# A decoder layer whose attention, norm and feed-forward tails go one tile of 128 tokens at a time

### What is the reference?

```python
def attn(x, w_attn, w_proj):              # 16 heads of 16; one key and one value head for all
    qkv = x @ w_attn
    q = qkv[..., :256] in heads; k = qkv[..., 256:272]; v = qkv[..., 272:]
    att = einsum('bhqd,bkd->bhqk', q, k) / 4, causal mask
    return softmax(att) @ v, heads joined, @ w_proj

def xattn(x, ctx, Wq, Wkv, Wproj, q_gamma, k_gamma):
    q = rmsnorm(x @ Wq in heads) * q_gamma
    k, v = ctx @ Wkv in heads; k = rmsnorm(k) * k_gamma
    return softmax(q @ k^T / 4) @ v, heads joined, @ Wproj

def ffn(x, weights, scale, bias):
    w = (weights >= 0) * 2 - 1
    return clip((x @ w^T) * scale + bias, -100, 100)

x = layernorm(x + attn(x, ...))           # layernorm: (x - mean) / sqrt(var + 1e-5)
x = layernorm(x + xattn(x, ctx, ...))
x = layernorm(x + ffn(x, ...))            # x, ctx: (16, 256, 256) fp32
```

### What was edited?

From `t2` on, every step of the tails (`t2`, `t3`, `x1T`, `x2T`, `ffn` on TensorE, their copies on ScalarE, sums, statistics, norms, bias and clip on VectorE, the inverse roots on GpSimd) is split into two, one for each tile of 128 tokens, with signals of their own. Each half takes a bank turn of its own, so a round has 55 turns of the ring of four in place of 48. The `q` projection still takes both tiles at once. `ORDER` is replaced on all five engines, with other lags, and the number of keep-busy products (dummy matmuls without an effect on the output) at the start is raised by two each in two places; for the last batch `x2T` has 16 of them ahead of the first tile and 2 ahead of the second.

```diff
--- before.py
+++ after.py
@@ -29,7 +29,7 @@
 CLIP = 100.0
 MASKED = -1e30
 
-LOAD_WAIT, START_WAIT, MAX_WAIT, ROWS_WAIT, NORM_WAIT, COPY_WAIT = 8, 10, 4, 11, 16, 2
+LOAD_WAIT, START_WAIT, MAX_WAIT, ROWS_WAIT, NORM_WAIT, COPY_WAIT = 10, 12, 4, 11, 16, 2
...
@@ -48,32 +48,36 @@
 
 ORDER = {
     "SP": """
-loadC@3 mX@5 weights:0@3 loadR@3 loadX weights:1@3 kXstack:0@4 kXstack:1@4 qXstack:0@4 kXstack:2@4 qXstack:1@4
-qXstack:2@4 mS@2 store@7 qSstack:0@1 qSstack:1@1 qSstack:2@1
+kXstack:0@5 kXstack:1@5 qXstack:0@5 qXstack:1@5 qXstack:2@5 weights:1@4 mS@3 kXstack:2@5 weights:0@3 loadR@3
+qSstack:0@2 qSstack:1@2 qSstack:2@2 mX@5 loadC@3 store@8 loadX
 """,
     "PE": """
-kv:0@4 maxX:0@5 maxX:1@5 qkS:0@3 t2X@6 maxX:2@5 qkS:1@3 maxX:3@5 maxX:4@5 qkS:2@3 maxX:5@5 qkS:3@3 qkS:4@3 maxX:6@5
-t3X@6 qkS:5@3 maxX:7@5 qkS:6@3 maxX:8@5 qkS:7@3 maxX:9@5 qkS:8@3 maxX:10@5 maxX:11@5 qkS:9@3 qkS:10@3 maxX:12@5
-qkS:11@3 kv:1@4 maxX:13@5 x1T@4 maxX:14@5 maxX:15@5 pvS:0@3 mX@5 q@4 pvS:1@3 vT@2 maxS:0@2 qkX:0@5 qkX:1@5 t1S:0@3
-qkX:2@5 t1S:1@3 qkX:3@5 maxS:1@2 qkX:4@5 qkX:5@5 maxS:2@2 kvS@1 qkX:6@5 maxS:3@2 qkX:7@5 maxS:4@2 qkX:8@5 t2S@3
-qkX:9@5 maxS:5@2 qkX:10@5 maxS:6@2 qkX:11@5 maxS:7@2 maxS:8@2 kX@4 qkX:12@5 maxS:9@2 qkX:13@5 maxS:10@2 qkX:14@5
-qkX:15@5 pvX:0@5 qX@4 t3S@3 mS@2 x2T@6 pvX:1@5 ffn@6 qS t1X:0@5 t1X:1@5
+kvS@1 mS@2 t3S:1@3 pvX:1@5 x2T:0@6 qS kv:0@3 t1X:0@5 ffn:0@6 t1X:1@5 qkS:0@2 qkS:1@2 t2X:0@5 maxX:0@4 qkS:2@2 maxX:1@4
+maxX:2@4 t2X:1@5 qkS:3@2 qkS:4@2 maxX:3@4 qkS:5@2 maxX:4@4 qkS:6@2 t3X:0@5 qkS:7@2 maxX:5@4 maxX:6@4 maxX:7@4 qkS:8@2
+maxX:8@4 qkS:9@2 t3X:1@5 x2T:1@6 kv:1@3 maxX:9@4 x1T:0@3 maxX:10@4 qkS:10@2 maxX:11@4 qkS:11@2 maxX:12@4 x1T:1@3
+maxX:13@4 pvS:0@2 maxX:14@4 maxX:15@4 q@3 mX@4 pvS:1@2 ffn:1@6 vT@1 maxS:0@1 t1S:0@2 maxS:1@1 maxS:2@1 qkX:0@4 qkX:1@4
+qkX:2@4 maxS:3@1 t2S:0@2 qkX:3@4 t1S:1@2 maxS:4@1 qkX:4@4 qkX:5@4 maxS:5@1 qkX:6@4 t3S:0@2 qkX:7@4 maxS:6@1 maxS:7@1
+qkX:8@4 maxS:8@1 qkX:9@4 maxS:9@1 qkX:10@4 qkX:11@4 kX@3 qkX:12@4 maxS:10@1 qkX:13@4 t2S:1@2 qkX:14@4 qkX:15@4 pvX:0@4
+qX@3
 """,
     "ACT": """
-expX:9@5 expX:10@5 expX:11@5 expX:12@5 kX@4 expX:13@5 kXMid@4 expX:14@5 qX@4 expX:15@5 otX:0@5 kHigh@1 mS@2 qXMid@4
-x2T@6 otX:1@5 qS kv:0@3 expS:0@2 t2X@5 expS:1@2 expS:2@2 expS:3@2 expS:4@2 expS:5@2 expS:6@2 expS:7@2 expS:8@2
-expS:9@2 qMid kMid@1 expS:10@2 kv:1@3 expS:11@2 x1T@3 kSq@3 mX@4 otS:0@2 q@3 qSq@3 otS:1@2 expX:0@4 vS@1 expX:1@4
-expX:2@4 expX:3@4 expX:4@4 expX:5@4 kvT expX:6@4 expX:7@4 expX:8@4 t2S@2
+expS:2@3 expS:3@3 t2X:1@6 expS:4@3 expS:5@3 expS:6@3 expS:7@3 expS:8@3 x2T:1@7 qMid@1 kv:1@4 x1T:0@4 expS:9@3
+expS:10@3 expS:11@3 x1T:1@4 otS:0@3 kSq@4 kMid@2 mX@5 q@4 qSq@4 otS:1@3 vS@2 expX:0@5 expX:1@5 expX:2@5 expX:3@5
+t2S:0@3 expX:4@5 expX:5@5 expX:6@5 expX:7@5 expX:8@5 expX:9@5 expX:10@5 expX:11@5 expX:12@5 kX@4 expX:13@5 kXMid@4
+expX:14@5 t2S:1@3 qX@4 expX:15@5 otX:0@5 qXMid@4 mS@2 kvT@1 kHigh@1 qS otX:1@5 x2T:0@6 kv:0@3 expS:0@2 t2X:0@5
+expS:1@2
 """,
     "DVE": """
-maxX:10@5 maxX:11@5 ln1@4 maxX:12@5 maxX:13@5 maxX:14@5 maxX:15@5 kSum@4 mX@5 kLow@2 stats2@6 qSum@4 maxS:0@2 aggr2@6
-t1S:0@3 setFfn@5 t1S:1@3 maxS:1@2 maxS:2@2 maxS:3@2 kN@4 maxS:4@2 maxS:5@2 maxS:6@2 maxS:7@2 setGamma@4 maxS:8@2
-fClip@7 maxS:9@2 kXRest@4 qN@4 maxS:10@2 fSum@7 ln2@6 stats3@7 aggr3@7 qXRest@4 kXLow@4 mS@2 kRest@1 ln3@7 qXLow@4
-sum1@3 stats1@3 aggr1@3 qLow@1 fBias@6 t1X:0@5 qRest t1X:1@5 maxX:0@4 maxX:1@4 maxX:2@4 maxX:3@4 maxX:4@4 maxX:5@4
-maxX:6@4 sum2@5 maxX:7@4 maxX:8@4 maxX:9@4
+sum1:1@3 qXLow@4 stats3:1@7 mS@2 kXLow@4 aggr3:1@7 ln3:0@7 kRest@1 stats1:1@3 aggr1:0@3 qRest setGamma@2 t1X:0@5
+aggr1:1@3 fBias:0@6 t1X:1@5 fClip:0@6 maxX:0@4 maxX:1@4 maxX:2@4 maxX:3@4 maxX:4@4 sum2:0@5 maxX:5@4 maxX:6@4 maxX:7@4
+stats2:0@5 sum2:1@5 maxX:8@4 ln1:0@3 ln1:1@3 aggr2:0@5 maxX:9@4 maxX:10@4 maxX:11@4 maxX:12@4 maxX:13@4 maxX:14@4
+maxX:15@4 kSum@3 setFfn@3 kLow@1 fSum:0@6 mX@4 stats2:1@5 ln3:1@7 aggr2:1@5 ln2:0@5 qSum@3 fBias:1@6 maxS:0@1 t1S:0@2
+maxS:1@1 maxS:2@1 maxS:3@1 maxS:4@1 t1S:1@2 maxS:5@1 sum1:0@2 maxS:6@1 kN@3 stats3:0@6 maxS:7@1 maxS:8@1 fClip:1@6
+aggr3:0@6 fSum:1@6 maxS:9@1 kXRest@3 qN@3 stats1:0@2 maxS:10@1 ln2:1@5 qLow qXRest@3
 """,
     "POOL": """
-rstd3@5 rstd1@1 vX:0@2 vX:1@2 mask:0 mask:1 mask:2 mask:3 mask:4 mask:5 rsK@1 rsQ@1 rstd2@3
+mask:5@1 rsK@2 rsQ@2 rstd2:1@4 rstd3:0@5 rstd1:0@1 vX:0@2 vX:1@2 rstd1:1@1 mask:0 mask:1 mask:2 rstd3:1@5 mask:3
+mask:4 rstd2:0@3
 """,
 }
...
+
+            def transpose_tile(step, t, b, src):
+                w = Use(step, t, b)
+                if w.n:
+                    pe.wait_ge(w.drained, w.n)
+                for c in range(DC):
+                    mm = pe.transpose(w[:, c * P:(c + 1) * P], src[:, t, c * P:(c + 1) * P], ident[:, :])
                 mm.then_inc(w.filled, 1)
 
             def project_tokens(step, k, b, srcT, weights, tile_at):
@@ -569,22 +582,21 @@
                 return step
 
             def t2(tag):
-                def step(b, k):
-                    for t in range(TT):
-                        source = Use("t1" + tag, t, b)
-                        pe.wait_ge(source.drained, source.n + 1)
-                    transpose_tokens("t2" + tag, b, on[tag])
+                def step(b, t):
+                    source = Use("t1" + tag, t, b)
+                    pe.wait_ge(source.drained, source.n + 1)
+                    transpose_tile("t2" + tag, t, b, on[tag])
                 return step
 
             def t3(tag, weights, loaded, n_loaded):
-                def step(b, k):
+                def step(b, t):
                     if b == 0:
                         pe.wait_ge(loaded, n_loaded)
                     if tag == "X" and b == B - 1:
                         keep_busy(COPY_WAIT)
-                    source = Use("t2" + tag, 0, b)
+                    source = Use("t2" + tag, t, b)
                     pe.wait_ge(source.drained, source.n + 1)
-                    project_tokens("t3" + tag, 0, b, onT[tag], weights, {0: 0, 1: D})
+                    project_tokens("t3" + tag, t, b, onT[tag], weights, {t: 0})
                 return step
 
...
-            def x1T_(b, k):
-                pe.wait_ge(signal["x1"], done(b, "x1"))
-                transpose_tokens("x1T", b, x1[b % 2])
+            def x1T_(b, t):
+                pe.wait_ge(signal["x1"], done(b, "x1", t + 1))
+                transpose_tile("x1T", t, b, x1[b % 2])
 
             def q_(b, k):
                 if b == 0:
                     pe.wait_ge(proj_in, 32)
-                source = Use("x1T", 0, b)
-                pe.wait_ge(source.drained, source.n + 1)
+                for t in range(TT):
+                    source = Use("x1T", t, b)
+                    pe.wait_ge(source.drained, source.n + 1)
                 project_tokens("q", 0, b, x1T, wqx, {0: 0, 1: D})
 
             def qX(b, k):
                 pe.wait_ge(signal["q_norm"], done(b, "q_norm"))
                 transpose_tokens("qX", b, normed["q"])
 
-            def x2T_(b, k):
+            def x2T_(b, t):
                 if b == B - 1:
-                    keep_busy(NORM_WAIT)
-                pe.wait_ge(signal["x2"], done(b, "x2"))
-                transpose_tokens("x2T", b, x2)
-
-            def ffn(b, k):
+                    keep_busy(NORM_WAIT if t == 0 else COPY_WAIT)
+                pe.wait_ge(signal["x2"], done(b, "x2", t + 1))
+                transpose_tile("x2T", t, b, x2)
+
+            def ffn(b, t):
                 if b == 0:
                     pe.wait_ge(ffn_set, 1)
                 if b == B - 1:
                     keep_busy(COPY_WAIT)
-                source = Use("x2T", 0, b)
+                source = Use("x2T", t, b)
                 pe.wait_ge(source.drained, source.n + 1)
-                project_tokens("ffn", 0, b, x2T, wfT, {0: 0, 1: D})
+                project_tokens("ffn", t, b, x2T, wfT, {t: 0})
...
-            def copy_out(step, dst, product):
-                def emit(b, k):
-                    if b >= 1:
-
-                        before = Use(product, 0, b - 1)
+            def copy_out(step, dst, product, parts):
+                def emit(b, t):
+                    if b >= 1:
+
+                        before = Use(product, min(t, parts - 1), b - 1)
                         act.wait_ge(before.filled, before.n + 1)
-                    w = Use(step, 0, b)
+                    w = Use(step, t, b)
                     act.wait_ge(w.filled, w.n + 1)
-                    act.activation(flat(dst), w[:, :], ACT.Copy).then_inc(w.drained, 1)
+                    act.activation(dst[:, :, t * P:(t + 1) * P], w[:, 0:D].rearrange("p (c q) -> p c q", c=DC),
+                                   ACT.Copy).then_inc(w.drained, 1)
                 return emit
...
-            def sum1_(b, k):
-                w = Use("t3S", 0, b)
+            def sum1_(b, t):
+                w = Use("t3S", t, b)
                 dve.wait_ge(w.filled, w.n + 1)
                 dve.wait_ge(signal["x_res"], done(b, "x_res"))
                 if b >= 1:
```

(134 more changed lines are left out.)

11 lines of the change are left out of this document (4 added, 7 removed), and 6 rows, old and new, of the table SIGNALS.

### What does the profiler show before the change?

One profiled execution on the slowest core, in us unless ns is written; L12 is line 12 of the kernel. 1 busy time (PEld: TensorE's weight loads), 2 busy tenths in 40 slices (PEclk: granted clock), 3 DMA queues, 4 the chain that ended last, 5 costly groups with the idle time before them and its releaser, 6 DMA issues. The chain is left out here.

```text
span 693.8 us, 16011 instructions
## 1 busy us (share of the span) xinstructions
PE 653.4 (94%) x5575; PEld 454.2 (65%) x5575; DVE 538.8 (78%) x1160; ACT 435.6 (63%) x849; POOL 336.4 (48%) x306
## 2 busy tenths in 40 slices
PE   7889799999999999999999999999999999987884
PEld 4455476776767677777767677777767676544452
DVE  2464788788988888898988888898989898684824
ACT  2436486758768585857677675858576776727050
POOL 4217372635547372736545473726455554617001
PEclk9899999999999999999999999999999999999999
DMA  5043333333322233333323223333323231312100
GB/s 159 12 143 92 93 94 94 93 94 85 102 71 71 82 90 106 93 108 93 101 81 93 71 75 92 93 109 94 108 78 93 78 99 42 93 31 69 41 17 31
DMA packets 64512, 58.33 MB, mean 84 GB/s; under 512 B 9136, under 2 KB 64176, under 8 KB 64432
## 3 DMA queue, kind: packets, MB, share of 16 engines
q1 hardware_dynamic: 64432, 57.31, 29.4%
HBM read 14.81 MB, written 4.19 MB: 27 GB/s over the span
## 5 line engine op out<-in xcount | busy, mean ns | idle before, releaser
L883 DVE TENSOR_REDUCE peakX<-work 128x2 f32<-128x512 f32 x256 | 158.3, 684 | 9.6 <-PE work L463 9.5
L1106 POOL TENSOR_SCALAR_AFFINE_SELECT ptS<-ptS 128x512 f32<-128x512 f32 (+1 forms) x96 | 80.4, 844 | 143.8 <-ACT ptS L740 141.5
L748 ACT ACTIVATE ptX<-score 128x512 f32<-128x512 f32 x256 | 138.0, 621 | 9.5 <-PE score L509 8.1
L740 ACT ACTIVATE ptS<-score 128x512 f32<-128x512 f32 x192 | 103.0, 604 | 19.3 <-PE score L494 16.7
L871 DVE TENSOR_REDUCE peakS<-work 128x2 f32<-128x512 f32 (+3 forms) x176 | 104.1, 636 | 13.7 <-PE work L445 13.7
L509 PE MATMUL score<-qaX,kaX 98*128 98x256 bf16 x512 | 91.6, 276 | 7.3 <-DMA qaX<-negX 5.3
L1136 POOL TENSOR_SCALAR ve<-mv 128x2 f32<-128x2 f32 x48 | 15.9, 331 | 164.5 <-DVE mv L979 164.5
L463 PE MATMUL work<-kaX,qaX 96*128 96x256 bf16 x512 | 89.9, 273 | 4.0 <-DMA qaX<-q_parts 2.9
L1120 POOL TENSOR_TENSOR k_rsq<-k_msq,halfpow 128x32 f32<-128x32 f32 x16 | 87.2, 5451 | 2.6 <-POOL k_msq L1115 0.4
L1120 POOL TENSOR_TENSOR q_rsq<-q_msq,halfpow 128x32 f32<-128x32 f32 x16 | 86.9, 5432 | 2.3
L463 PEld LDWEIGHTS work<-kaX,qaX 96*128 96x128 bf16 x512 | 46.5, 98 | 50.8 <-issue 15.2
(11 more groups left out here) (117 smaller groups left out, 1224.8 us busy)
## 6 DMA issues: line engine op xcount, KB each, us to landing
qaS<-partS SPq DMA_DIRECT2D x96, 128.0 KB, 2.4
kaX<-k_parts SPq DMA_DIRECT2D x96, 128.0 KB, 2.4
qaX<-q_parts SPq DMA_DIRECT2D x96, 128.0 KB, 2.4
xT<-in_xT SPq DMA_DIRECT2D x16, 256.0 KB, 3.0
ctxT<-in_ctxT SPq DMA_DIRECT2D x16, 256.0 KB, 3.0
x_res<-in_x SPq DMA_DIRECT2D x16, 256.0 KB, 3.0
out<-x SPq DMA_DIRECT2D x16, 256.0 KB, 2.3
wkvx<-in_wkv SPq DMA_DIRECT2D x1, 512.0 KB, 6.2
```

The costliest lines, as they stand in the source:

```text
L740: act.activation(dst, score_of(b, "S", c)[:, :], ACT.Exp, scale=SCALE)\
L748: act.activation(ptX[:, kt, h:h + 2, :].rearrange("p h q -> p (h q)"), score_of(b, "X", c)[:, :], ACT.Exp, scale=SCALE).then_inc(signal["e ...
L883: dve.tensor_reduce(top[:, t, h:h + 2], w[:, :].rearrange("p (h k) -> p h k", h=2), AX.X, ALU.max).then_inc(w.drained, 1)
L1106: pool.affine_select(out=pt, in_=pt, compare_op=ALU.is_ge, fill=0.0, base=0, pattern=[[0, pairs], [QB, BLOCKS // 2], [0, DC], [1, QB]], ch ...
```

### How long did it take before?

| | value |
|---|---|
| time, median of 3 runs | 694.62 us (691.75 to 696.72) |
| profiled execution | 695.47 us, span 693.8 us |
| TensorE (PE) busy | 653.4 us, 94%, 5575 instructions |
| VectorE (DVE) busy | 538.8 us, 78%, 1160 instructions |
| ScalarE (ACT) busy | 435.6 us, 63%, 849 instructions |
| GpSimd (POOL) busy | 336.4 us, 48%, 306 instructions |
| granted TensorE clock, 120 to 620 us | 1.00 |

### Did it help?

New time over old: 1.011, so slower.

The changed kernel takes 703.6 us (median of 4 runs, 700.78 to 704.87) against 695.15 us (4 runs, 691.75 to 696.72): a ratio of 1.011, 95% interval 1.0081 to 1.014. It is slower by 8.4 us. The profiled execution is the quickest of its four, 700.78 us, where that of the kernel before took 695.47 us; so the two traces show 5.3 us of the 8.4. The changed kernel's four executions had mean granted clocks of 0.986 and 0.986 (700.78 and 702.42 us), 0.979 and 0.978 (704.87 and 704.78 us).

The account below looks back on a forecast made before the run. The prediction took each batch to be paced by the handing over between engines, VectorE being the tightest. From 694.6 us, +3 (VectorE), -3 (drain) and -8 (steady part) gave 687 us, range 674 to 703.

Parts of the forecast that it names:

- TensorE waits in the middle: Between fill and drain, cross-score products at 176 ns against 110 back to back include waits for banks: -8 us.
- VectorE's extra time: Four additions and the clip, halved, add about 0.8 us a batch, 13 us over 16; a quarter charged: +3 us.
- The drain: Last reciprocal to last normalisation, 17.3 us, should need 12 to 13 with staggered tiles; about 2 given back: -3 us.
- The order: Steady part: new order with halved tails holds each bank for less, about 0.5 us a batch back: -8 us.
- The strongest other side: Seven more bank turns and added VectorE time cost 0.8 us a batch, drain gains nothing: near 707 us; slower 0.20.

### Why was the prediction wrong?

**What decided it.** The change took 703.6 us instead of 695.15 us, where 687 us had been forecast. The main cause is that between fill and drain there was no waiting to win back: in the trace a batch in the middle costs 38.43 us before and 38.46 us after, where the forecast had 0.5 us a batch less. With that gain gone, what the change adds at the two ends is left as a loss. The forecast's sum had no term for the fill, which the new order makes later: in the first 170 us TensorE is busy for 154.59 us before and 152.50 us after, at the same granted clock of 0.97, so about 2 of the 5.3 us by which the two traces differ are lost there. The other 3 us lie behind the middle, where 3.45 us of keep-busy products now stand in the last chain and the clock is lower from 620 to 660 us (0.91 against 0.96). One step shows the fill larger, because the order also moves it against the others: the first cross-attention score product starts at 97.1 us before and at 100.7 us after.

That the late fill goes with the order more than with the halves is what ten kernels point to: in the old order that product starts at 97.1 us (the kernel before), 97.8 us (all steps halved), 97.3 us (instructions halved) and 95.8 us (two operand buffers); in the new order at 100.7 to 104.5 us with halves (five kernels with small edits) and at 106.6 us with whole steps. It is not cleanly shown. These are single executions, and the later ones among them also had a lower granted clock in the first 100 us: 0.95 to 0.97 in the old order, 0.95 in the changed kernel, 0.90 to 0.93 in the other four with halves, 0.88 with whole steps. At the same clock of 0.95 it is 95.8 to 97.3 us against 100.7 us, and that comparison has order and halves together. The keep-busy products added at the start are not seen to delay it: the first self-attention score product comes at 26.20 us with them and at 26.87 us without.

The last 3 us of the 8.4 are between executions: the profiled execution of the changed kernel was the quickest of four, and the two slowest (704.87 and 704.78 us) had a mean granted clock of 0.979 and 0.978 against its 0.986. No trace shows them, so where they lost it stays open.

**"TensorE waits in the middle": the step that failed.** The forecast took 160 score products with 28.2 us of busy time (176 ns each) against 110 ns each near the end, and read the rest as waiting for banks; from that it promised 8 us. The timeline of TensorE in the middle (start us, busy us, line, count), first of the kernel before and then of the changed one, shows what these numbers are:

```profile
250.19 0.38 PE L509 MATMUL score<-qaX,kaX 98*128 98x256 bf16 x2
250.42 0.60 PE L567 MATMUL work<-ident,otS 128*128 128x128 f32 x4
...
254.97 0.34 PE L455 MATMUL work<-kaS,qaS 96*128 96x192 bf16 x2
255.14 0.22 PE L458 MATMUL work<-causal,select 128*128 128x128 bf16 x1
255.20 0.60 PE L522 MATMUL score<-qaX,kaX 98*128 98x256 bf16 x4
255.64 0.33 PE L455 MATMUL work<-kaS,qaS 96*128 96x192 bf16 x2
255.81 0.22 PE L458 MATMUL work<-causal,select 128*128 128x128 bf16 x1
255.87 0.38 PE L522 MATMUL score<-qaX,kaX 98*128 98x256 bf16 x2
256.08 1.05 PE L399 MATMUL work<-wp,onTS 128*128 128x256 f32 x4
```

Each step starts before the one ahead of it ends. The pair at 255.87 is busy for 0.38 us, but the next product starts 0.21 us later: a pair holds the issue for 0.21 us, no longer than the 0.22 us back to back near the end, and its busy time is longer because the tail of a product overlaps the next. In the kernel before the same pairs start 0.22 to 0.23 us ahead of their successors. So 160 products in pairs cost about 18 us of TensorE (80 x 0.22), and the 10 us that the forecast read as waiting are overlap. The Trainium skill (Perfetto Trace Analysis, Identifying the Most-Contended Engine) warns that matmul busy time is not a good measure of how close a kernel is to the roofline, since pipelined products look smaller in the trace. Here they look longer: 272 ns each stand for 110 ns of issue. The measurement decides; the warning as such holds, and heeding it would have put the forecast's largest term in doubt.

**VectorE's extra time: right in size, wrong in effect.** Halved instructions were forecast to add 0.8 us of VectorE time a batch; they added 0.875 us (552.8 - 538.8 over 16). A quarter of it was to cost 3 us. With bias and clip of the feed-forward left out, VectorE was busy 536.1 us, less than in the kernel before, and the time stayed at 702.81 us with 38.46 us a batch. In the changed kernel it cost nothing that these runs can tell from zero.

**The drain: the mechanism was right, what takes the gain back was undersized.** Halves were to bring the last chain, from the last reciprocal to the last norm, from 17.3 us down to 12 or 13, with about 2 us given back. It came to 17.1 us. Sixteen keep-busy products (3.45 us), which go ahead of the last batch's transpose behind the second norm, now stand behind the previous batch's half product: they start at 685.03 us, the norm they were to bridge ends at 685.35 us, and they run 3.1 us past it. With 2 in place of 16 the kernel took 699.96 us, 3.6 us less, and the end lay 34.7 us behind the step `negX` of the last batch (which turns its row maxima into an operand) instead of 37.6 (38.0 before). So halving is worth about 3 us in the drain, as forecast, if the filler is cut with it.

**The order: together with the halves it was to give 8 us back, and gave none.** In the middle it did what it had to: halved steps in the old order took 772.81 us and 44.5 us a batch, because a halved transpose waits 2.8 us in each batch for a PSUM bank that the first sum has still to drain, and the granted clock falls behind that wait (0.97 from 300 to 500 us, where the kernel before has 1.00). Placed apart in the new order they cost 38.46 us. But whole steps in that order took 718.92 us, with the latest fill and the lowest clock in it. The halves need such an order, and the loss lies at the ends.

**The strongest other side was near in its number by luck.** Seven more bank turns a batch and all of VectorE's added time on the pace were to cost 0.8 us a batch, and the drain was to gain nothing, which ended near 707 us. The bank turns do bite in the old order, where halved steps took 772.81 us; in the changed kernel the middle is level, so that mechanism is not what made it slower.

**What stays open.** Which wait of the new order delays the fill. Two buffers for the stacked self-attention rows, which take away the wait that the trace shows at batches 2 to 4, left the first cross-attention score product at 101.1 us (701.29 us in all, an interval that overlaps the change's); a lower clock in its first 100 us, 0.93 against 0.95, can hide 2 us at most. At the ends of the pipeline the row-maxima step `mX` was put ahead of the projection `q`, and two steps ahead of the second value product `pvX:1`: that gave 704.51 us where the changed kernel with 2 keep-busy products in place of 16 had taken 699.96. The wait at `pvX:1` shrank from 3.8 to 2.3 us, and no time came back. No run names a single step that holds the delay, and none separates the order from the clock that fell with it.

### What carries over to other kernels?

Before promising time from TensorE's waits, look at the starts of successive steps in the timeline, not at busy time per instruction. Where a step's start lies no further from the next one's than it does back to back (0.21 to 0.23 us for a pair here, in the middle and near the end), there is no waiting in it that finer steps could win back. The Trainium skill (Perfetto Trace Analysis, Optimizing Scalar/DVE Operations) says that breaking up instructions may allow work to be completed sooner where Scalar or Vector are not saturated but cause bubbles on other engines. The trace agrees in the sense that TensorE had hardly any bubbles in the middle (busy 198.41 of 200 us), and the halves won nothing there, 38.43 against 38.46 us a batch.

In a software pipeline a new order has to be judged at three places apart: a batch in the middle, the time at which an early batch passes a fixed step, and the distance from the last batch's step to the end. Use more than one step as the mark: here one said 4.2 us for the fill, another 1.8 us. Keep-busy filler is sized to a wait; when the wait shortens or other work moves into it, the filler becomes the critical path.

### What did the runs show of the hardware?

Two instructions of half the size that follow each other on VectorE cost little more than one: a sum over 512 columns that reads a PSUM bank took 0.67 us, its two halves back to back 0.75 us, though each half alone is 0.42 us long: 0.08 us more for one instruction more. A sum of two SBUF operands went from 0.68 to 0.75 us, 0.07 us more. The Trainium skill (Perfetto Trace Analysis, Optimizing Scalar/DVE Operations) gives about 60 ns of overhead for each VectorE instruction on SBUF, which the trace roughly bears out, and about 125 ns on PSUM, where the 0.08 us measured here is less and decides. On GpSimd, whose times in the profile are rough, the inverse root of two columns took 720 ns and that of one column 671 ns in the kernel with halved instructions, so two halves take nearly twice as long as the whole; there VectorE's norms waited 3.7 us in five batches where they had waited 0.5.

The granted clock differs at the ends. From 620 to 660 us the windows view gives 0.96 before and 0.91 in the changed kernel: by the two levels of 2.4 and 1.2 GHz that is 3.2 and 7.2 us at 1.2 GHz. In the changed kernel TensorE waited 2.54 us for a DMA until 631.82 us and was busy for 0.77 us of the 3.3 us from 629.0 to 632.3 us; from 632.5 to 639.0 us the clock was 0.50. The halved steps in the old order show the same once a batch: busy 0.41 us of the 3.5 us from 326.0 to 329.5 us, the clock 0.50 from 329.7 to 332.9 us, and 1.00 again from 333.2 us. Between executions of one kernel the longest times go with the lowest clocks: with the fewer keep-busy products, 698.5 us at a mean of 0.986 and 705.98 us at 0.978.
